# One state product in six moved to GpSimd, by way of a ScalarE copy out of PSUM

### What is the reference?

```python
dt = softplus(u_conv @ Wdt + bdt)
Bt = (u_conv @ WB + bB).reshape(B, L, dm, ds)      # dm = 192, ds = 16
Ct = (u_conv @ WC + bC).reshape(B, L, dm, ds)
def step(s, inputs):
    dt_t, u_t, B_tt, C_tt = inputs
    s = s * exp(dt_t[..., None] * A) + dt_t[..., None] * B_tt * u_t[..., None]
    y = sum(C_tt * s, axis=-1) + D * u_t
    return s, y
```

### What was edited?

For units 4, 10, 16, 22, 28, 34 and 40, ScalarE copies C out of PSUM to SBUF after the decay of unit m+2; GpSimd multiplies the copy by the state, waits for that, and adds the product to y. VectorE's instruction makes only the input product there. The states get four buffers in place of three. TensorE waits for the copy before it writes that bank again. Two start-up semaphores of the slot stage become one.

```diff
-            factors = t("factors", [P, N_DTU + 3, W2T])
+            factors = t("factors", [P, N_DTU + 4, W2T])
...
+            out_copy, cstate_p = t("out_copy", [P, W2T]), t("cstate_p", [P, W2T])
...
-                return factors[:, N_DTU + m % 3]
+                return factors[:, N_DTU + m % 4]
...
+            def by_pool(m):
+
+                return 2 <= m < ALL_UNITS - 2 and m % 6 == 4
+
+            def pool_nth(m):
+                return sum(map(by_pool, range(m + 1)))
...
                         pe.wait_ge(s_mul, m + 1)
+                        if m >= 3 and by_pool(m - 3):
+                            pe.wait_ge(s_copied, pool_nth(m - 3))
...
+                            if by_pool(m - 2):
+                                act.wait_ge(s_BC, m + 2)
+                                act.wait_ge(s_acc, m - 4)
+                                nc.scalar.copy(out_copy[:], pb[output_bank(m - 2)][:, 0:W2T]).then_inc(s_copied, 1)
...
+                        elif by_pool(m - 1):
+                            last = nc.vector.tensor_tensor(input_of(m + 2), pb[b][:, 0:W2T], dtu[:, j, segment(n)], ALU.mult)
                         elif m + 2 < ALL_UNITS:
-                            d, h = 2 * j + segment(n), N_DTU + (m - 1) % 3
+                            d, h = 2 * j + segment(n), N_DTU + (m - 1) % 4
...
-                            pool.wait_ge(s_mul, m + 4)
                             pool.wait_ge(F["y0"], j + 1)
                             if m:
                                 pool.wait_ge(s_acc, m)
                             total = y[:, j, segment(n)]
-                            nc.gpsimd.tensor_tensor(total, total, cstate_of(m), ALU.add).then_inc(s_acc, 1)
+                            if by_pool(m):
+                                pool.wait_ge(s_copied, pool_nth(m))
+                                pool.wait_ge(s_scan, m + 1)
+                                nc.gpsimd.tensor_tensor(cstate_p[:], out_copy[:], state_of(m), ALU.mult).then_inc(s_state, 1)
+                                pool.wait_ge(s_state, pool_nth(m))
+                                nc.gpsimd.tensor_tensor(total, total, cstate_p[:], ALU.add).then_inc(s_acc, 1)
+                            else:
+                                pool.wait_ge(s_mul, m + 4)
+                                nc.gpsimd.tensor_tensor(total, total, cstate_of(m), ALU.add).then_inc(s_acc, 1)
```

More of the change, by code:

```diff
@@ L1521, in ssm_and_slots @@
             s_bias = sem("residual_with_bias")
+            s_copied, s_state = sem("output_copied"), sem("state_multiplied")
             FD, BD = 7, 11
@@ L2138, in slot_experts @@
         out_t, out_i = sb("out_t", [P, B, D]), sb("out_i", [N_IMG, B, D])
-        x_zero, x_one = sem("expert_zeros"), sem("expert_ones")
+        x_one = sem("expert_ones")
         x_h, x_g, x_y, x_ye = sem("expert_hidden"), sem("expert_gelu"), sem("expert_y"), sem("expert_y_copied")
@@ L2179, in _ @@
                 load_table(nc, GELU_SET)
-                act.wait_ge(x_one, 1)
+                act.wait_ge(x_one, 2)
                 for e in range(NE):
@@ L2191, in _ @@
             def _(dve):
-                nc.vector.memset(hid[:], 0.0).then_inc(x_zero, 1)
-                dve.wait_ge(x_zero, 1)
+                nc.vector.memset(hid[:], 0.0).then_inc(x_one, 1)
+                dve.wait_ge(x_one, 1)
                 for e in range(NE):
```

### What did one profiled run look like?

One profiled execution on the slowest core, in us unless ns is written; L12 is line 12 of the kernel. 1 busy time (PEld: TensorE's weight loads), 2 busy tenths in 40 slices (PEclk: granted clock), 3 DMA queues, 4 the chain that ended last, 5 costly groups with the idle time before them and its releaser, 6 DMA issues. The chain is left out here.

```text
span 416.6 us, 10566 instructions; the slowest of 8 cores (409.7 to 416.6 us)
## 1 busy us (share of the span) xinstructions
PE 350.2 (84%) x4061; PEld 255.5 (61%) x4061; DVE 326.0 (78%) x754; ACT 227.4 (55%) x489; POOL 176.7 (42%) x198
## 2 busy tenths in 40 slices
PE   0186978888988988979989898689979997999886
PEld 0174757776767976669868578255646654555353
DVE  2687786698878887888788889789999989895232
ACT  1326685675876957976658765158553322330230
POOL 4234273215662215551134622460758966564100
PEclk9998798899998999999999999899999999899998
DMA  6489992436368058180160030000000000000001
GB/s 148 96 245 204 248 232 45 116 96 135 137 147 210 13 127 207 39 220 25 20 139 3 3 97 12 2 1 0 2 0 2 2 2 0 2 1 2 0 0 48
DMA packets 18707, 31.53 MB, mean 76 GB/s; under 512 B 3274, under 2 KB 12209, under 8 KB 18402
## 3 DMA queue, kind: packets, MB, share of 16 engines
q1 hardware_dynamic: 18078, 29.24, 28.4%
q10 hardware_dynamic: 388, 1.24, 1.2%
q0 software_dynamic: 192, 0.39, 0.5%
HBM read 30.25 MB, written 0.50 MB: 74 GB/s over the span
## 5 line engine op out<-in xcount | busy, mean ns | idle before, releaser
L1261 POOL TENSOR_TENSOR shift<-key_bias,neg_max 128x384 bf16<-128x384 bf16 x64 | 55.0, 890 | 58.8 <-DVE neg_max L1061 58.8
L2106 POOL TENSOR_TENSOR y<-y,products 128x328 f32<-128x328 f32 x48 | 59.1, 1231 | 39.7 <-DVE products L2025 38.8
L1821 ACT ACTIVATE decay<-dt,a_neg 128x326 f32<-128x326 f32 x48 | 27.0, 566 | 46.1 <-DVE factors L2042 45.5
L1558 PE MATMUL quad<-u,wC 128*128 128x328 f16 (+1 forms) x240 | 42.1, 307 | 5.0 <-DVE products L2025 5.0
L1558 PE MATMUL quad<-u,wB 128*128 128x328 f16 (+1 forms) x240 | 41.9, 306 | 0.3 <-DVE products L2008 0.3
L2042 DVE TENSOR_TENSOR_SCAN factors<-decay,products 128x328 f32<-128x328 f32 x48 | 40.8, 851 | 0.2 <-ACT decay L1821 0.2
L2025 DVE TENSOR_TENSOR products<-quad,factors 128x656 f32<-128x656 f32 x45 | 36.7, 816 | 4.4 <-PE quad L1558 4.3
L888 ACT ACTIVATE probsT<-txt_scores 128x768 f32<-128x768 f32 x32 | 26.0, 811 | 15.5 <-PE txt_scores L675 14.8
L1558 PEld LDWEIGHTS quad<-u,wC 128*128 128x128 f16 (+1 forms) x240 | 21.4, 98 | 21.0 <-DVE products L2025 10.5
L1061 DVE TENSOR_REDUCE neg_max<-txt_scores 128x6 f32<-128x768 f32 x32 | 29.0, 947 | 3.3 <-PE txt_scores L658 3.3
L1558 PEld LDWEIGHTS quad<-u,wB 128*128 128x128 f16 (+1 forms) x240 | 23.5, 98 | 11.6 <-DVE products L2008 0.8
(11 more groups left out here) (326 smaller groups left out, 892.0 us busy)
## 6 DMA issues: line engine op xcount, KB each, us to landing
w_raw<-in_w SPq DMA_DIRECT2D x12, 192.0 KB
w_raw<-in_w SPq DMA_DIRECT2D x4, 576.0 KB
stage<-in_wB SPq DMA_DIRECT2D x12, 192.0 KB
tok_w<-in_tok_w SPq DMA_DIRECT2D x2, 1152.0 KB, 12.2
stage<-in_wC SPq DMA_DIRECT2D x12, 192.0 KB
w_qkv_raw<-in_wqkv SPq DMA_DIRECT2D x9, 240.0 KB
tok_xT<-in_tok_xT SPq DMA_DIRECT2D x2, 912.0 KB, 13.9
w_raw<-in_w SPq DMA_DIRECT2D x4, 384.0 KB
```

What stands on the lines that cost most here:

```text
L1261: nc.gpsimd.tensor_tensor(shift[:, r], key_bias[:, g % B:g % B + 1, :].to_broadcast([P, 3, S]), neg_max[:, r].unsqueeze(2).to_broadcast([P ...
L1558: last = nc.tensor.matmul(bank[:, 0:W2T], w[0:r, piece, a, at], u16[0:r, j, b, :], start=(k == 0), stop=(k == len(PASSES) - 1))
L1821: nc.scalar.activation(decay[:, n % 2, :, 1:], dt[:, j, segment(n)].rearrange("p (s t) -> p s t", s=2)[:, :, 1:], ACT.Exp, scale=a_neg[:, ...
L2106: nc.gpsimd.tensor_tensor(total, total, cstate_of(m), ALU.add).then_inc(s_acc, 1)
```

### How fast was the old version?

| before | |
|---|---|
| median of 3 runs | 421.28 us (419.39 to 421.49) |
| the profiled execution's own time | 418.39 us |
| its span on the slowest core | 416.6 us |
| busy share PE, DVE, ACT, POOL | 84%, 78%, 55%, 42% |
| the 48 scans, first start to last start | 288.8 to 376.6 us |
| DVE and PE busy of the 10 us from 315 us | 10.00 and 10.00 us |
| POOL and ACT busy there | 8.82 and 3.62 us |
| granted clock there; from 345 to 365 us | 1.00; 0.91 and 0.92 |

### Did it help?

The edit cost 1.5% of the run time.

The changed kernel takes 427.53 us (median of 4 runs, 425.62 to 428.62) against 420.33 us before in the same batch: a ratio of 1.0148, 95% interval 1.0092 to 1.0204. The prediction was 421.8 us, 418.8 to 424.6 us. In all ratios, executions in a slower state of the chip, which comes now and then whatever the kernel, are left out on both sides.

What follows compares the result with a forecast made beforehand. VectorE was taken to set the pace in the scans; gains of 1.0 us, dense-stretch losses of 1.3 us and blocked scans of 0.5 us gave about +0.8 us, no measurable change: 421.8 us, range 418.8 to 424.6 us.

Steps and rivals of the forecast that it cites:

- GpSimd has no room in the dense stretch: Dense scan stretch: GpSimd's sum takes 1.30 of each 1.48 us, so units 10, 16 and 22 lose some 0.45 us each.
- The wait itself: VectorE's product of unit m+3 waits for GpSimd's sum of unit m; 1.48 us more on GpSimd overruns by about 0.8 us.
- the 0.35 us saved: VectorE's seven changed products shorten from 816 ns to about 468 ns, 0.35 us each, 2.4 us if every one counts.
- units 4, 28 and 34 gain 0.35 us each, and unit 40 nothing: Off the dense stretch three units give 1.0 us in all; at unit 40 VectorE already waits for TensorE.
- one or two held scans: GpSimd instructions no longer starting just behind a scan's start may block scans by 0.7 us each; 0.5 us in the sum.
- a scan and a GpSimd instruction exclude each other: In the dense stretch the two seem not to run together, so a second GpSimd instruction costs about a period, 1.48 us.
- the way named as strongest on the slow side: GpSimd out of step, seven scans blocked 0.7 us each: 4.9 less 2.4 us, plus 1 us of waits, about 424.8 us.
- its own sum: Over the whole kernel: -1.0 us gained, +1.3 us lost in the dense stretch, +0.5 us blocked scans, about +0.8 us.

### Why was the prediction wrong?

**The main cause of the measured outcome** is the seven products on GpSimd and the time that they take there. With only 8 of their 328 columns multiplied, all else as changed, the kernel took 421.87 us (1.0014 of before) in place of 427.53 us (1.0148). The cost has two parts, both shown in the traces. First, 2.4 us of waits and held instructions in VectorE's chain, on every core. Second, some 2.8 us of loss at TensorE's lower clock, in the mean of the cores: 2.2 us in the scans, 0.6 us in the tail. A remaining 0.8 us lies ahead of the first scan, in unchanged code, and is not explained. These make 6.0 us; the time of the slowest core moved by 7.2 us, and the difference is not broken down.

**That GpSimd has no room in the dense stretch, so units 10, 16 and 22 lose** was right in kind, too small in size. Put at 0.45 us each, 1.3 us in all, they lost 0.63, 0.88 and 1.08 us, 2.6 us in all. The wait itself was forecast well: 0.8 us expected, 0.88 and 0.87 us measured at units 16 and 22. At unit 10 there was no such wait; a scan held to 1.51 us made the loss. What was missing is that the 0.35 us saved does not arrive either. The short product brings the next scan forward into GpSimd's running sum, and that scan takes 1.07 us in place of 0.83. Two small VectorE instructions behind unit 22, which gate the first pair's output, took 1.58 us in place of 0.90, a sum between them; they did so with the shortened product too.

**That units 4, 28 and 34 gain 0.35 us each, and unit 40 nothing,** failed at unit 4: it lost 0.41 us. GpSimd's second instruction started ahead of the scan, which then took 1.40 us. For one or two held scans the prediction allowed 0.5 us. In fact the 48 scans were together 1.8 us longer than before. Units 28 and 34 gained 0.28 and 0.12 us, less than forecast, and unit 40 gained 0.18 us.

**That a scan and a GpSimd instruction exclude each other** held in kind. GpSimd's sum takes 0.88 us alone and 1.20 to 1.50 us when a scan runs first; a scan takes 0.83 us alone and up to 1.55 us when GpSimd runs first. The products that read PSUM keep their 0.81 us beside GpSimd. The Trainium skill, page "SBUF — State Buffer", section "SBUF: two separate sides", calls the port pair of VectorE and GpSimd an exclusive lock, which is taken by the one that starts first and, against a GpSimd instruction, concerns VectorE instructions with two SBUF inputs. The traces agree on which instructions are held: the scan has two such inputs, the product one. That the other one blocks fully, as the section says, they do not show: a scan runs from 323.22 us for 0.83 us, and the sum that starts at 323.47 us, 0.58 us before that scan's end, takes 1.25 us and not the 1.46 us of a full block. The prediction priced the exclusion at one or two scans; in the changed kernel the scan behind five of the seven moved units (4, 10, 16, 22 and 34) took 1.06 to 1.51 us.

**What the sum had no term for is TensorE's clock,** and this is the step that failed most. The prediction took the schedule's length as the only thing that moves. But behind unit 34 TensorE is idle for 2.1 us, and on half of the cores the clock already fell there before the change, with up to 2.9 us lost. In the changed kernel seven of eight cores lost 3.0 us. Five filler matmuls in that gap kept the clock at 1.00 and took the loss behind it away on all cores; that kernel took 425.39 us. The held scan behind unit 10 also stretched another idle time of TensorE from 1.61 to 2.25 us, and three of eight cores lost 1.1 us of clock there. With units 28, 34 and 40 alone moved, the scans were 1.0 us shorter than before but for the clock, and the kernel was slower by a ratio of 1.0123. The low clock between 345 and 365 us (0.91 and 0.92) stood in the trace before, and so did the cores' different scan spans (86.4 to 89.3 us); the prediction read neither.

The range failed with it: the way named as strongest on the slow side gave 424.8 us, all of it from waits and held scans. The 2.4 us of waits alone, on the 420.33 us of before, would have ended at 422.7 us, inside the range; the clock carried it out. The forecast of 421.8 us is also 0.3 us below its own sum, as 0.8 us on the 421.28 us then known gives 422.1 us; that changes nothing in the outcome.

### What carries over to other kernels?

An engine that is busy for 42% of the span can have no idle time where the work would go. Read the stretch, and count the time in which it shares a lock with the bottleneck, not its busy share. Before work is taken off the critical engine, look at where that engine's next instruction then starts, and what is running there. Where the trace shows TensorE's clock falling behind a gap on some cores, the schedule around it is a source of change of its own: compare all cores step by step, and fill the gap first, so that the rest of a change can be measured; here the filler took the loss at scans 38 to 40 away, and the low clock of the tail stayed.

### What did the runs show of the hardware?

A start 0.05 us later can decide which of the two is held. In the kernels with the new order of waits on GpSimd, its sum starts 0.22 us after the product that releases it, before it was 0.17 us. Where no unit before 28 was moved, the step from scan 9 to scan 10 fell from 2.20 to 1.49 us. Unit 34 alone moved, timeline at scan 9 (core 1):

```profile
305.21 0.84 DVE L2059 TENSOR_TENSOR_SCAN factors<-decay,products 128x328 f32<-128x328 f32 x1 [0.15 <-ACT decay L1832]
305.23 1.50 POOL L2130 TENSOR_TENSOR y<-y,products 128x328 f32<-128x328 f32 x1 [0.22 <-DVE products L2042]
```

The scan comes 0.02 us ahead and takes 0.84 us; in the kernel before, at the same scan, GpSimd started at 303.90 us and the scan at 303.93 us, and the scan took 1.55 us. That the order of waits makes the 0.05 us is argued, not tested; those kernels also have the fourth state buffer.

A GpSimd product of 8 columns is not free: 0.20 us at its shortest, and beside VectorE's scans 0.56 us in the median and 0.73 us at most, against 0.88 us for 328 columns alone. So what was split off to GpSimd here paid for each instruction, however short.
